# Four-layer graph network: spread and triangle constants read from PSUM, attention's merge one quad later

### Which function is being tuned?

```python
hidden = x @ W0.T + b0                                          # layer 0: dst/src swapped
x = norm(x + segment_sum(edge_weight * hidden[dst], src))       # weighted scatter-add to the sources
m = relu(concat(x[src], x[dst], edge_weight1) @ W_msg + b_msg)  # layer 1
aggr = segment_sum(m, dst)
x = norm(x + x @ W_res + relu(concat(x, aggr) @ W_upd + b_upd))
q, k, v = x @ Wq + bq, x @ Wk + bk, x @ Wv + bv                 # layer 2: 4 heads of 32
s = einsum('ehc,ehc->eh', q[dst], k[src]) / sqrt(32)
w = exp(s - segment_max(s, dst)[dst]); w = w / segment_sum(w, dst)[dst]
x = norm(x + segment_sum(v[src] * w, dst) + x @ Wr + br)
msg = (x @ W3[rel] + b3[rel])[src]                              # layer 3: 4 relations
x = norm(x + x @ W3[-1] + b3[-1] + segment_max(msg, dst))
```

### Which lines change?

In the first edge stage two small matmuls with the identity put the strict lower triangle (`lower`, 128x128) and the two columns of partition numbers (`iota`) into a PSUM bank once. VectorE's spreads become a tensor_tensor that compares with the column in PSUM, broadcast along the row, in place of a tensor_scalar with the column in SBUF; the product with the triangle reads the triangle from PSUM. In the second edge stage the two columns are added to the PSUM bank that already held the place row, and its spreads take the same form. Attention's spreads are left as they were; its merge moves from lag 6 to lag 7 on VectorE.

```diff
 # edges_sum0
+        fixed_ps, fixed_made = m.ps("fixed", [P, QE]), m.sem("fixed_made")
...
             pe.wait_ge(place_value_made, 1)
+            pe.matmul(fixed_ps[:, 0:P], keep.ident[:, :], lower[:, :], start=True, stop=True)
+            pe.matmul(fixed_ps[:, P:P + 2], keep.ident[:, :], keep.iota[:, :], start=True, stop=True).then_inc(fixed_made, 1)
...
+            v.wait_ge(fixed_made, 1)
...
-                    spread_half = v.tensor_scalar(spread[:, h, half, :], rel[:, h, :], keep.iota[:, half:half + 1], None, ALU.is_equal)
+                    spread_half = v.tensor_tensor(spread[:, h, half, :], rel[:, h, :], fixed_ps[:, P + half:P + half + 1].broadcast_to([P, GE]), ALU.is_equal)
...
-                v.tensor_tensor(masked[:, :, :], equal[:, j % 2, :, :], lower[:, :].unsqueeze(1).broadcast_to([P, QUAD, P]), ALU.mult).then_inc(masked_made, 1)
+                v.tensor_tensor(masked[:, :, :], equal[:, j % 2, :, :], fixed_ps[:, 0:P].unsqueeze(1).broadcast_to([P, QUAD, P]), ALU.mult).then_inc(masked_made, 1)
...
 # edges_sum1
-            pe.matmul(place_ps[:, 0:P], keep.ident[:, :], place_row[:, :], start=True, stop=True).then_inc(place_made, 1)
+            pe.matmul(place_ps[:, 0:P], keep.ident[:, :], place_row[:, :], start=True, stop=True)
+            pe.matmul(place_ps[:, P:P + 2], keep.ident[:, :], keep.iota[:, :], start=True, stop=True).then_inc(place_made, 1)
...
-                    ins = v.tensor_scalar(spread[:, j % 2, half, :], rel[:, h, j * QE:(j + 1) * QE], keep.iota[:, half:half + 1], None, ALU.is_equal)
+                    ins = v.tensor_tensor(spread[:, j % 2, half, :], rel[:, h, j * QE:(j + 1) * QE], place_ps[:, P + half:P + half + 1].broadcast_to([P, QE]), ALU.is_equal)
...
 # edges_attend2
-            pipelined(v, [(spreads, -1), (scores, 0), (at_group(maxima), 4), (weigh, 5), (merge, 6), (at_group(chain), 5)])
+            pipelined(v, [(spreads, -1), (scores, 0), (at_group(maxima), 4), (weigh, 5), (merge, 7), (at_group(chain), 5)])
```

### What did one profiled run look like?

How to read it: one execution, slowest core, us unless ns; L and a number is a source line. 1 busy time by engine, 2 the same in 40 slices (tenths; PEclk the granted TensorE clock), 3 DMA queues, 4 the chain that set the end, 5 groups by cost and what they waited for, 6 DMA issues and landing times. The chain is left out here.

```text
span 10689.9 us, 186479 instructions
## 1 busy us (share of the span) xinstructions
PE 6771.6 (63%) x44074; PEld 5844.9 (55%) x44074; DVE 4844.9 (45%) x10177; ACT 3433.5 (32%) x11766; POOL 7645.6 (72%) x6864
## 2 busy tenths in 40 slices
PE   1345445545543699999996577777775455555553
PEld 1344444444442388888884477777774245555553
DVE  3233333333333533333334677777776533333333
ACT  0122222222221244444442255555553123333333
POOL 5688888888886577777773577777773267777776
PEclk7677777777776899999997799999997677777776
DMA  6444444444445644444443466666663222222222
GB/s 188 75 51 53 53 51 53 53 52 51 53 53 92 217 131 130 133 130 130 130 130 112 126 174 174 174 175 174 175 174 106 98 76 79 81 79 80 81 79 80
DMA packets 1050246, 1150.33 MB, mean 108 GB/s; under 512 B 309721, under 2 KB 788124, under 8 KB 1049856
## 3 DMA queue, kind: packets, MB, share of 16 engines
q0 software_dynamic: 429632, 591.51, 28.3%
q1 hardware_dynamic: 568870, 531.76, 16.5%
q10 hardware_dynamic: 51648, 25.96, 0.8%
HBM read 820.56 MB, written 328.04 MB: 107 GB/s over the span
## 5 line engine op out<-in xcount | busy, mean ns | idle before, releaser
L435 POOL DMA_INDIRECT acc<-edge_sums,edge_ix x1568 | 2528.6, 1613 | 531.2 <-issue 319.8
L799 POOL DMA_INDIRECT edge_rows<-kv,edge_ix x1568 | 1535.9, 980 | 577.9 <-issue 451.0
L799 POOL DMA_INDIRECT edge_rows<-a,edge_ix x1568 | 1511.7, 964 | 509.7 <-issue 466.0
L799 POOL DMA_INDIRECT edge_rows<-types,edge_ix x1568 | 1479.6, 944 | 502.6 <-issue 470.6
L473 PE MATMUL edge_sum_psum<-edge_weighted,edge_equal 128*128 128x128 f32 x3136 | 527.3, 323 | 1460.9 <-ACT edge_weighted L489 1460.9
L473 PEld LDWEIGHTS edge_sum_psum<-edge_weighted,edge_equal 128*128 128x128 f32 x3136 | 481.6, 235 | 1476.4 <-issue 1476.4
L942 DVE TENSOR_SCALAR edge_spread<-edge_rel,keep_iota 128x512 f32<-128x512 bf16 x784 | 363.4, 505 | 1285.4 <-PE edge_msg_psum L886 1276.5
L462 PE MATMUL edge_row_psum<-edge_tab,edge_spread 128*128 x6272 | 914.1, 305 | 0.0
L462 PEld LDWEIGHTS edge_row_psum<-edge_tab,edge_spread 128*128 128x128 f32 x6272 | 834.8, 214 | 109.0 <-issue 109.0
L883 PEld LDWEIGHTS edge_msg_psum<-rows_tab,edge_spread 128*128 128x128 f32 x6272 | 779.8, 196 | 193.8 <-issue 193.8
L1012 PE MATMUL edge_in_psum<-keep_ident,edge_rows 128*128 128x128 f32 x1568 | 334.0, 350 | 839.1 <-DMA edge_rows<-types,edge_ix 835.0
(11 more groups left out here) (178 smaller groups left out, 13314.3 us busy)
## 6 DMA issues: line engine op xcount, KB each, us to landing
edge_rel<-rel SPq DMA_DIRECT2D x196, 512.0 KB
hot<-edge_hot SPq DMA_DIRECT2D x392, 256.0 KB
edge_hot<-hot SPq DMA_DIRECT2D x392, 256.0 KB
edge_rel<-rel SPq DMA_DIRECT2D x392, 128.0 KB
edge_far<-far SPq DMA_DIRECT2D x98, 512.0 KB
acc<-pro_zero ACTq DMA_DIRECT2D x56, 448.0 KB
acc<-edge_sums,edge_ix POOLq DMA_INDIRECT x1568
node_in<-acc SPq DMA_DIRECT2D x56, 448.0 KB
```

Source lines behind the costliest of these rows:

```text
L435: pool.indirect_dma_start(out=t[f"acc{e % ACCS}"][:, :], out_offset=bass.IndirectOffsetOnAxis(ap=ix[:, h, e:e + 1], axis=0), in_=sums[:, h ...
L799: pool.indirect_dma_start(out=self.rows[:, h, e, :], out_offset=None, in_=table[:, :], in_offset=bass.IndirectOffsetOnAxis(ap=self.ix[:, h ...
```

### How fast was the old version?

| what | value |
|---|---|
| time, median of 3 runs | 10696.57 us (10694.18 to 10701.43) |
| profiled execution | 10691.63 us, its span 10689.9 us |
| busy over the span | PE 63%, PEld 55%, DVE 45%, ACT 32%, POOL 72% |
| window 560 to 2700 us, inside the first edge stage: POOL, PE, DVE, ACT busy | 1799.75, 1079.70, 802.96, 454.49 us of 2140 |
| window 5250 to 8000 us, with attention | 1872.62, 2107.30, 1836.74, 1234.09 us of 2750 |
| mean of one indirect DMA on POOL: first stage, second, attention, last | 1613, 964, 980, 944 ns |

### What did the forecast say?

The prediction took GpSimd to bound the first edge stage, lead the second and set attention's floor. It summed 100 + 15 + 75 = 190 us saved, giving 10506 us, with a range from 10430 to 10625.

### What happened to the run time?

Run time went down by 1.8%.

The kernel after took 10509.25 us in the median (10505.06 to 10516.74, 4 runs) against 10697.94 us before (10694.18 to 10701.43, 4 runs): a ratio of 0.9824, 95% interval 0.9807 to 0.9841, or 189 us less. The profiled execution spans 10508.3 us.

What follows compares the result with a forecast made beforehand.

Steps and rivals of the forecast that it cites:

- The first stage is bound by GpSimd, and the long scatters come from the spreads: First edge stage: GpSimd's scatters and 0.30 us gaps fill the window; tensor_scalar spreads lose 0.075 us x 1568 scatters, 118 us.
- With the column in PSUM most of it comes back: First edge stage: most of the 118 us lost by scatters returns once the spreads' column lies in PSUM; 100 us counted.
- The spreads take about 2.3 us and VectorE has the time: First edge stage: spreads slow to about 2.3 us each, by the 692 ns of 512 elements; VectorE has time to spare.
- The triangle in PSUM changes nothing that is seen: First edge stage: moving the triangle to PSUM has no visible effect; no time was counted for it.
- The second stage, counted 15 us: Second edge stage: GpSimd leads, gathers 964 ns against 944, 31 us in all; TensorE nearly full, so 15 us gained.
- Attention, counted 75 us: Attention: merge one quad later cuts perhaps 1.3 of ScalarE's 3.2 us wait per group; at most about 113 us, 75 counted.
- The way to the other side: Strongest rival: longer spreads still hold GpSimd, later merge delays ScalarE's copies, 30 us in each stage, 10750 us; slower: 0.04.

### Why was the prediction right, and where its terms missed?

**The main cause.** The kernel is 189 us faster (ratio 0.9824) because GpSimd, which issues the indirect DMAs and leads the edge stages, is held up less. VectorE's spreads and triangle product no longer hold it in the first two edge stages: the 1568 scatters fell from 1.613 to 1.545 us each, and the first stage from 3005.3 to 2897.7 us; the gathers of the second fell from 964 to 946 ns, and the stage by 28.2 us. With these parts alone, the merge back at lag 6, the kernel took 10552.49 us beside 10689.05 before. In attention the later merge lets GpSimd wait less: the stage went from 2098.4 to 2045.6 us, and with the merge alone the kernel took 10615.62 us beside 10684.43.

**The first stage is bound by GpSimd, and the long scatters come from the spreads: right.** The gap between scatters was 0.30 us before and after, so the stage is the sum of scatters and gaps, and the 106.7 us taken from the scatters came off the stage (107.6 us shorter). In the trace of before, between 600 and 2700 us, all 137 scatters that took over 0.03 us more than 1.543 overlapped the tensor_scalar spreads, 78.4 us in 69 groups. The loss was put at 118 us from a mean of 1.615 us and a shortest scatter of 1.54; over the whole stage it is 1568 x (1.613 - 1.543) = 110 us.

**With the column in PSUM most of it comes back, counted 100 us: right, 107.6 measured, but for a reason that the forecast left half open.** It takes two things together. With the slow tensor_tensor form and the column left in SBUF the kernel took 10805.19 us, slower than the 10684.43 before, with scatters of 1.614 us; with the column in PSUM and the fast tensor_scalar form kept it took 10679.64 us, with scatters of 1.613. Of the forms measured, only the tensor_tensor whose second input lies in PSUM leaves GpSimd alone. The Trainium skill has this rule on its page SBUF — State Buffer, section Who interferes with whom: a VectorE instruction with at most one SBUF input and outside the two-port fast modes does not contend with GpSimd. The traces agree: 1.614 and 1.613 us with one condition broken, 1.545 with both kept. The same section has a tensor_tensor with two SBUF inputs contend with GpSimd's reads of SBUF, and infers that it does not hold up the generation of descriptors, which needs the write interface. Here it did hold the instruction of an indirect DMA, with gathers of 1032 ns in place of 964 and scatters of up to 3485 ns.

The two forms hold a scatter at different moments, which the forecast did not see. Between 600 and 2700 us of the trace of before, 69 scatters stood still from 0.13 us after their start while a spread was under way, and 68 from 1.42 to 1.46 us after it, held by a spread that had begun 0.28 to 0.78 us after them. With the tensor_tensor and the column in SBUF there was the first kind alone: 138 scatters, while 69 that had a spread under way at 1.42 us, begun after the 0.13, were not long. Two kinds of short hold cost as much as one kind of long hold, 78.4 and 78.9 us, which is why the slow form alone left the mean scatter where it was. What GpSimd does at the two moments is not shown.

**The spreads take about 2.3 us and VectorE has the time: right, though not from the row that it names.** Four times the 692 ns of 512 elements would be 2.8 us. The new spreads took 684 ns for 512 elements and 2280 for 2048, so about 1.04 ns for an element and 0.15 us for the instruction. GpSimd's idle time in the stage stayed, 531.2 us before and 535.0 after. The Trainium skill's page VectorE: DVE Perf Modes, section on the perf-mode tier table, gives 2293 ns for a float32 tensor_tensor of 2048 elements; this case's trace agrees with 2280 ns (bf16 and float32 in, float32 out).

**"The triangle in PSUM changes nothing that is seen": wrong.** With everything of the change but the triangle, which was read from SBUF again, the first stage took 2924.4 us and not 2897.7: 26.7 of the 107.6 us hang on the triangle, and 98 scatters were long by 27.4 us together, each with a product under way 0.13 us after its start. In the trace of before nothing of it could be seen: between 600 and 2700 us the product never began in the first 0.7 us of a scatter, and of 1093 scatters only two had one under way 0.13 us after their start, which ended within 0.03 us. (Of the 328 scatters that overlap a product there 84 were long, all of them beside a spread too, so it is not so that no scatter beside a product was long; the product just was not what held them.) With the longer spreads it moved, and in some groups it covers that point. The trace of before showed that the two did not meet, not that the product could not hold a scatter.

**The second stage, counted 15 us: right in kind, 28.2 measured.** The term was half of the 31 us between gathers of 964 and 944 ns, because TensorE looked nearly full. TensorE was not the limit: GpSimd waited for it for 0.3 us in all, and nearly the whole of the 31 us came off. In the kernels with the triangle or the merge put back, whose spreads here are the same, the gathers took 944 ns and the stage 1956.5 us, 31.8 less than before.

**Attention, counted 75 us: right in kind, 52.8 measured.** The forecast was that with the merge one quad later VectorE would find its data ready, come to the next maxima sooner, and so ScalarE's wait for them would shrink by 1.3 us in each of 98 groups. VectorE's wait for ScalarE in the merge did not go, but fell from 311.1 to 192.4 us (groups by line, whole span, before and after):

```profile
L1358 DVE SCALAR_TENSOR_TENSOR sums_acc<-sums_acc,edge_fade,edge_first 128x2 f32 x1568 | 352.4, 225 | 371.5 <-ACT edge_first L1269 229.4 <-ACT sums_acc L1272 81.7 <-DVE sums_acc L1358 60.3
L1363 DVE SCALAR_TENSOR_TENSOR sums_acc<-sums_acc,edge_fade,edge_first 128x2 f32 x1568 | 351.8, 224 | 278.3 <-ACT edge_first L1274 124.7 <-DVE sums_acc L1363 85.5 <-ACT sums_acc L1277 67.7
```

ScalarE's waits in the two traces over the attention stage, before and then after (us in total, times, longest):

```profile
ACT edge_first L1269 <- PE edge_red_psum L1222: 600.1, 286, 3.8
...
ACT edge_ex L1235 <- DVE edge_less L1313: 312.3, 96, 3.7
...
ACT edge_fade L1256 <- DVE edge_down L1334: 79.8, 96, 6.3
```

```profile
ACT edge_first L1274 <- PE edge_red_psum L1227: 621.7, 287, 3.7
...
ACT edge_ex L1240 <- DVE edge_less L1318: 265.9, 96, 3.4
...
ACT edge_fade L1261 <- DVE edge_down L1339: 31.6, 86, 6.3
```

The wait for the maxima fell by 46.4 us, 0.5 us a group and not 1.3; the fades, a wait that the forecast did not count, gave another 48.2 us. Of these 94.6 us ScalarE lost 21.6 again in longer waits for TensorE's reduction, 11.8 in a new wait for merges, which now free its buffers later, and 7.1 in idle time with no wait shown. The 54 us left are about what the stage gained, and GpSimd's wait for the weighted values fell by 52.6 us. The gain could have been 113 us at most; 59.8 us of that wait remain.

With the merge alone the stage fell by 70.5 us. ScalarE's idle time before it takes the reduced quad accounts for most of the difference (groups by line, whole span: before, with the merge alone, after):

```profile
L1269 ACT ACTIVATE edge_first<-edge_red_psum,edge_fade 128x2 f32<-128x2 f32 x1568 | 418.4, 267 | 646.9 <-PE edge_red_psum L1222 626.3 <-issue 20.3
L1269 ACT ACTIVATE edge_first<-edge_red_psum,edge_fade 128x2 f32<-128x2 f32 x1568 | 418.5, 267 | 674.0 <-PE edge_red_psum L1222 645.5 <-issue 21.1 <-DVE sums_acc L1358 7.1
L1274 ACT ACTIVATE edge_first<-edge_red_psum,edge_fade 128x2 f32<-128x2 f32 x1568 | 419.4, 267 | 687.1 <-PE edge_red_psum L1227 647.6 <-issue 27.4 <-DVE sums_acc L1363 11.8
```

It grew by 27.1 us with the merge alone and by 40.2 in the whole change. Why the whole change gets 14 to 18 us less out of the same edit is open.

**The way to the other side did not come.** The forecast's strongest rival was a slower kernel, 10750 us: the longer spreads still hold GpSimd, and ScalarE's copies wait for buffers, 30 us in each stage. The first half is just what happens with the column left in SBUF (the second stage 107 us longer); the second half exists, at 11.8 us. The time forecast, 10506 us, is 3 us from the 10509.25 measured, with the first and second stage under-counted by 21 us and attention over-counted by 22, so its closeness is luck.

Not measured: attention's own spreads still are fast tensor_scalar instructions, and its gathers still take 979 ns against 946 in the stages without. What removing that would give is not known; PSUM has no free bank there, and a column in a bank that TensorE writes during the stage would have to be ordered with those writes.

### What carries over to other kernels?

When GpSimd issues indirect DMAs and its instructions come in two lengths, look at what VectorE runs under the long ones, and cure them with an instruction that is both out of the fast form and short of a second SBUF input: either step alone gave nothing here, or cost 1%. A helper that looks innocent in the trace may only be out of phase; if it is of the kind that holds GpSimd, move it as well, since the cure of the first cause shifts it. In a pipeline of several engines, a step that hardly anybody waits for (here the merge: ScalarE waited 11.8 us for it in its late place) can run a step late, so that the engine which carries it does not stand before it while others wait for that engine.

### What did the runs show of the hardware?

- A tensor_tensor with both inputs in SBUF holds GpSimd's indirect DMAs: with 128x512 spreads the gathers took 1032 ns, against 944 to 946 with the column in PSUM, and with 128x2048 spreads single scatters took up to 3485 ns in place of 1543.
- Its hold begins about 0.13 us after a scatter's start and lasts until the VectorE instruction ends (0.36 us for a pair ending at 1530.10 and a scatter from 1529.61; 0.45 us for a product ending at 1522.39 and a scatter from 1521.81). A product of 0.69 us that falls later inside the scatter cost nothing.
- A tensor_scalar of this kind (bf16 in and f32 out, in SBUF) holds a scatter at that point and at a second one, 1.42 to 1.46 us after its start: 68 scatters of the kernel before were long by up to 0.64 us through a spread that began 0.28 us or more after them. The tensor_tensor held none of 69 at the second point.
- A tensor_scalar whose scalar column lies in PSUM keeps its fast rate (1285 ns in the median for 128x2048, beside 1281 with the column in SBUF) and holds GpSimd as before (scatters of 1613 ns).
- GpSimd's scatter holds VectorE in turn: the tensor_scalar over 128x16 at L540 took 455 ns in the mean before and 274 after, against 234 at its shortest. Of the 98 before, 92 began 0.53 to 0.56 us after a scatter's start and ended 1.02 to 1.03 us after it:

```profile
1526.14 1.54 POOL L435 DMA_INDIRECT acc<-edge_sums,edge_ix  x1 [0.31 <-issue]
1526.70 0.47 DVE L540 TENSOR_SCALAR edge_away<-edge_srcf,edge_trash 128x16 f32<-128x16 f32 x1
```
